# Residual sums of the middle recurrent layer on GpSimd instead of VectorE, the third layer's sums one loop index later

### What is the reference?

```python
# x: (64, 32, 128) = batch, steps, width; cond: (64, 128); float32
x = x + differential_attention(cond, x)      # per batch entry, 32 x 32 scores
x = x + lstm(x, h0=cond, L1_Wx, L1_Wh, L1_b)
x = x + rnn(x, h0=cond, L2_Wx, L2_Wh, L2_b)  # h = tanh(h @ Wh + x_t @ Wx + b)
x = x + lstm(x, h0=cond, L3_Wx, L3_Wh, L3_b)
# lstm step: a = x_t @ Wx + b + h @ Wh
#   i, f, o = sigmoid(a0), sigmoid(a1), sigmoid(a2); g = tanh(a3)
#   c = f * c + i * g; h = o * tanh(c)
```

### What was edited?

The two sums of layer two leave VectorE's list, where they stood behind layer one's hidden state, and go to GpSimd's. There they come after layer one's pair sum and ahead of layer three's. Each waits for its own step (h2_r), and the even one also for layer one's sum of the pair. The loop has one index more and each sum of layer three stands one index later; the order of layer one's and layer three's sums among themselves stays.

```diff
+            def sum2(t):
+                pool.wait_ge(h2_r, t + 1)
+                if t % 2 == 0:
+                    pool.wait_ge(L1.sum_r, t // 2 + 1)
+                nc.gpsimd.tensor_tensor(x_run[:, t, :], x_run[:, t, :], h2[:, t % 2, :], ALU.add).then_inc(sum2_r, 1)
+
-            for k in range(NP + 1):
+            for k in range(NP + 2):
+                if 0 <= k - 1 < NP:
+                    sum2(2 * k - 2)
+                    sum2(2 * k - 1)
+                if 0 <= k - 2 < NP - 1:
+                    sum3(k - 2)
                 if k < NP:
                     sum1(k)
-                if 0 <= k - 1 < NP - 1:
-                    sum3(k - 1)
...
-            def sum2(t):
-                if not 0 <= t < S:
-                    return
-                dve.wait_ge(h2_r, t + 1)
-                nc.vector.tensor_tensor(x_run[:, t, :], x_run[:, t, :], h2[:, t % 2, :],
-                                        ALU.add).then_inc(sum2_r, 1)
-
...
-                sum2(a - 2)
-                sum2(a - 1)
                 cell_terms(L3, a - 3)
```

### What did one profiled run look like?

The page is one execution under the profiler, slowest core; times in us unless marked ns, Lnnn a source line. Parts: engine busy times, 40 slices in busy tenths (PEclk is TensorE's granted clock), DMA queues, the critical chain, the costliest instruction groups (busy, mean ns, idle before and its releaser), DMA issues.

```text
span 111.5 us, 3970 instructions
## 1 busy us (share of the span) xinstructions
PE 101.4 (91%) x1466; PEld 86.1 (77%) x1466; DVE 86.0 (77%) x440; ACT 68.8 (62%) x347; POOL 31.5 (28%) x65
## 2 busy tenths in 40 slices
PE   6999989997989999999999999999999999896850
PEld 2556649996868898988989898898988989684620
DVE  0007997986888898989889898988989889895451
ACT  4174786973356686765768666686765768674420
POOL 7889468500101203031230303203031230303110
PEclk9999999999999999999999999999999999999997
DMA  2889100000000001010001000010010000000000
GB/s 65 250 253 389 67 0 0 0 3 6 0 3 9 0 24 28 1 29 3 24 0 32 24 6 24 0 32 21 3 29 1 24 9 26 24 6 24 0 24 24
DMA packets 4019, 4.13 MB, mean 37 GB/s; under 512 B 448, under 2 KB 3232, under 8 KB 4000
## 3 DMA queue, kind: packets, MB, share of 16 engines
q1 hardware_dynamic: 3712, 3.76, 10.8%
q10 hardware_dynamic: 288, 0.13, 0.4%
HBM read 2.84 MB, written 1.05 MB: 35 GB/s over the span
## 4 chain that ended last, share of the span: by engine, by line
DVE 55%; PE 29%; ACT 8%; issue 5%; DVEq 0%
DVE ig_fc L619 14%; DVE bank L625 12%; DVE hlo L658 6%; PE bank L807 5%; DVE h L639 5%; DVE hhi L631 5%; ACT gates L348 4%; PE bank L792 4%; DVE x_run L651 4%; PE bank L892 3%; PE bank L754 3%; DVE h2lo L645 3%; PE bank L731 3%; PE bank L801 2%; ACT bank L357 2%
## 5 line engine op out<-in xcount | busy, mean ns | idle before, releaser
L792 PE MATMUL bank<-x_run,WXs 128*128 128x128 f32 x256 | 38.2, 285 | 0.6 <-DVE x_run L651 0.6
L792 PEld LDWEIGHTS bank<-x_run,WXs 128*128 128x128 f32 x256 | 32.3, 192 | 1.4 <-DVE x_run L651 1.0
L348 ACT ACTIVATE gates<-bank 128x128 f32<-128x128 f32 x64 | 17.8, 278 | 13.3 <-PE bank L807 11.9
L619 DVE TENSOR_TENSOR ig_fc<-gates,bank 128x128 f32<-128x128 f32 x64 | 18.3, 286 | 8.0 <-ACT bank L357 7.4
L801 PE MATMUL bank<-hhi,WHhi 128*128 128x64 f16 x248 | 23.0, 193 | 1.1 <-DVE hhi L631 1.1
L254 POOL TENSOR_TENSOR x_run<-x_run,h 128x128 f32<-128x128 f32 x15 | 7.4, 491 | 56.3 <-DVE h L639 56.3
L801 PE MATMUL bank<-hhi,WHlo 128*128 128x64 f16 x248 | 22.7, 193 | 0.0
L373 ACT ACTIVATE bank<-bank 128x64 f32<-128x64 f32 x64 | 13.3, 208 | 11.8 <-DVE bank L625 9.6
L801 PEld LDWEIGHTS bank<-hhi,WHhi 128*128 128x128 f16 x248 | 17.6, 97 | 2.9 <-DVE hhi L631 2.1
L807 PE MATMUL bank<-hlo,WHhi 128*128 128x64 f16 x248 | 17.8, 194 | 1.7
L801 PEld LDWEIGHTS bank<-hhi,WHlo 128*128 128x128 f16 x248 | 16.9, 98 | 0.4
(11 more groups left out here) (100 smaller groups left out, 161.6 us busy)
## 6 DMA issues: line engine op xcount, KB each, us to landing
out<-x_run SPq DMA_DIRECT2D x16, 64.0 KB, 1.6
xT<-xT_in SPq DMA_DIRECT2D x3, 256.0 KB, 6.1
WH<-wh_in SPq DMA_DIRECT2D x1, 576.0 KB, 7.2
WX<-wx_in SPq DMA_DIRECT2D x1, 576.0 KB, 8.2
xT<-xT_in SPq DMA_DIRECT2D x2, 128.0 KB, 3.2
wv<-wv_in SPq DMA_DIRECT2D x1, 256.0 KB, 4.9
gb_in<-gate_bias_in SPq DMA_DIRECT2D x1, 144.0 KB, 3.9
wqk<-wqk_in ACTq DMA_DIRECT2D x2, 64.0 KB, 3.4
```

Source lines behind the costliest of these rows:

```text
L348: nc.scalar.activation(L.gates[:, 0:2, :], pair_cols(L.banks[(t // 2) % 2], 0, 2, t % 2), ACT.Sigmoid, scale=unscale).then_inc(L.if_r, 1)
L619: nc.vector.tensor_tensor(L.igfc[:, :, :], L.gates[:, 0:2, :], L.g_and_c, ALU.mult).then_inc(L.igfc_r, 1)
L792: last = mm(bank[L.banks[p % 2]][:, g * PB:(g + 1) * PB], WXs[:, L.w0 + g, :], x_of(p), start=False, stop=False, skip_group_check=True)
```

### What were the times without the change?

| what | value |
|---|---|
| time, median of 3 | 113.59 us |
| the profiled execution's own time | 113.3 us |
| its span in the trace | 111.5 us |
| PE busy | 101.4 us (91%) |
| DVE (VectorE) busy | 86.0 us (77%), 440 instructions |
| ACT (ScalarE) busy | 68.8 us (62%) |
| POOL (GpSimd) busy | 31.5 us (28%), 65 instructions |
| DVE sum of layer two, L651, 32 times | 218 ns median, first at 32.3, last at 103.2 us |
| two successive turns, start of the sums at L651 | 60.35 and 65.13 us |
| granted TensorE clock, mean | 0.994 |

### What did the forecast say?

Each 4.79 us turn was taken as bound by two recurrences sharing VectorE, TensorE and ScalarE. Sum: 113.59 - 0.2 (first turn) + 0.08 (last turn) = 113.5 us; predicted 113.45 us, 8 in 10 between 113.0 and 114.1.

### Did it help?

New time over old: 1.0059, so slower.

The changed kernel took 114.51 us (median of six, 113.77 to 114.86), the kernel before 113.45 us beside it; the ratio is 1.0059 with a 95% interval of [1.0033, 1.0085]. So it is slower by about 0.6%, and lies outside the forecast range of 113.0 to 114.1 us. The profiled execution took 114.4 us, its span is 112.6 us.

What follows compares the result with a forecast made beforehand.

Steps and rivals of the forecast that it cites:

- The sums fill a wait, 0 us per turn won: In each turn VectorE makes the two middle-layer sums while awaiting ScalarE's tanh; removing them gains 0 us per turn.
- GpSimd is in time for TensorE, 0 us per turn lost: In each turn GpSimd's second sum ends near 65.5 us, TensorE wants it at about 65.65 us; no loss.
- The strongest way to a slower kernel: GpSimd's sum takes 0.49 us, signals TensorE 0.06 us late in 15 turns: 114.4 us; over 0.5% slower had chance 0.18.
- 0.2 us won in the first turn: First turn: TensorE's 0.32 us wait for the sums shrinks as GpSimd makes them earlier, partly caught by layer one; 0.2 us off.
- 0.08 us lost in the last turn: Last turn: the final sum, 0.23 us, ahead of eight matmuls on the path, is some 0.08 us longer on GpSimd.
- 113.59 - 0.2 + 0.08: Whole kernel: 113.59 us, less 0.2 us in the first turn, plus 0.08 us in the last, gives 113.5 us.
- leaves ig_fc, and all behind it, where it was: VectorE, each turn: layer three's ig_fc needs the tanh ending at 65.47 us, so removing the sums changes 0 us.

### Why was the prediction wrong?

What was forecast: 113.45 us, no change, since the sums fill a wait in every turn. What was measured: 114.51 us, ratio 1.0059 [1.0033, 1.0085].

**The main cause** is two short stalls of VectorE that belong to fixed places of its instruction list. In the changed kernel VectorE stood still for about 0.25 us at the 192nd and at the 448th instruction, without a semaphore to wait for. Before the change the 192nd was a sum that had to wait anyway and the 448th a semaphore wait, and nothing behind them started late. Taking 32 sums out of the list moved the code behind them up, and both places came to lie on a hidden state in the middle of the recurrent chain, where 0.24 and 0.25 us of it became time of the kernel. With six tiny memsets at the list's head, in a wait, and nothing else changed, both stalls were gone and the ratio to the kernel before fell from 1.0063 to 1.0022, about 0.5 us. In the other direction, 22 memsets ahead of the unchanged list, all sums on VectorE, made two such stalls appear (13 turns of 62.68 instead of 62.18 us, ratio 1.0025 [1.0000, 1.0050], and 0.51 us among runs of like granted clock), and 28 made them vanish again (62.19 us, 0.9997).

The Trainium skill, "Runtime: NRT & Kernel Launch", section "Instruction fetch mechanics", says that an engine's instructions are fetched in blocks of 256 and that the crossing of a block's end is mostly hidden. The distance of the two stalls, 256 instructions, agrees with it; the packets in this trace do not. The packets of instructions that shift along with VectorE's list are of 8,192 bytes and come every 128 instructions: in the changed kernel at 23.59, 54.24, 77.95 and 101.76 us, each within 0.7 us of places 64, 192, 320 and 448. The second and the fourth start 0.67 and 0.68 us behind the stalled instruction, but the third lies as close behind place 320, where nothing was late. That the stall is a fetch is therefore my reading and not shown; what the runs show is that it goes with the place in the list. In five of the seven different lists that were profiled (before, six memsets, 28 memsets, spare sums, six memsets with the last two sums back) the two places cost nothing: they held a semaphore wait or a sum that waits for the instruction ahead of it. In the other two (changed, 22 memsets) both held a hidden state right behind another instruction of the chain, and cost 0.25 us each.

Point by point:

- "The sums fill a wait, 0 us per turn won": right. Twelve of 13 turns take 4.78 us as before, and ig_fc of layer three, the next instruction of VectorE, still starts 0.03 us behind the tanh that it needs.
- "GpSimd is in time for TensorE, 0 us per turn lost": right. Its sum took 0.32 us (0.25 to 0.35 forecast) and in these turns TensorE does not wait for it. The strongest way to a slower kernel, a sum of 0.49 us that reaches TensorE too late in 15 turns and gives 114.4 us, was therefore the wrong one; that its time is near is luck.
- "0.2 us won in the first turn": 0.15 us, in the changed kernel's two profiles alike (10.84 against 10.99 us from the first ig_fc to that of turn 2). TensorE's wait of 0.32 us is gone.
- "0.08 us lost in the last turn": 0.11 us by the stretch behind the 13 turns with the stalls taken off (9.25 against 9.14 us); with the six memsets and the last two sums back on VectorE it was 9.16 us.
- The failed step is the sum itself, "113.59 - 0.2 + 0.08", and the sentence that taking the sums away "leaves ig_fc, and all behind it, where it was". It took an instruction off an engine's list as if only its own time and its waits counted. The missing term was +0.49 us (0.24 and 0.25 us at the two stalls).

By the traces the change is worth -0.15 + 0.24 + 0.25 + 0.11 = +0.45 us, 0.4% of 113.45 us, inside the measured interval of 0.33% to 0.85%. The 0.2 us between this and the middle of the interval stay open. Among runs of like granted clock the changed kernel, measured again, was 0.62 us slower than the kernel before and with the six memsets 0.11 us: their difference, 0.51 us, is that of the two stalls, but each is 0.1 to 0.2 us above what its trace gives (+0.45 us, and about zero). The halved clock in the last turn, below, can be a part of the 0.2 us: by the mean clock it was there in 7 of 18 runs of the changed kernel, or in 10 if three runs at 0.985 are counted, against 17 of 58 of the kernel before. It does not explain what is left among runs of like clock, and whether it hits the changed kernel more often was not settled.

### What carries over to other kernels?

When a change adds or removes instructions on an engine whose chain sets the time, look in the new trace for single turns that are longer than their neighbours, and for idle time that the profile puts down to "issue", which is to say to nothing that it knows: compare turn by turn, not only in total. If such stalls sit a constant number of instructions apart, a few idle instructions ahead of the loop can move them to where they cost nothing, as six did here, and a difference of half a per cent between two kernels should be checked for this before it is put down to the edit. Work that the chain of waits lists may still fill a wait: ask what the next instruction would have waited for without it.

### What did the runs show of the hardware?

- VectorE's stalls by place: about 0.25 us each at instructions 192 and 448, in both profiles of the changed kernel and in that of the kernel before with 22 memsets. Place 320, halfway between, showed none in any of the eight profiles, but it never held a hidden state: five times it was a semaphore wait (in the changed kernel between hlo at 77.17 and hhi at 77.32 us, the usual spacing), twice an ig_fc, once an hhi right behind a semaphore wait. So it stays open whether the stalls come every 256 instructions or every 128.
- The granted clock can halve in the last turn. By the busy times of the stretch from 104 to 108 us (busy us and count of PE, PEld, DVE, ACT and POOL, then the granted clock, the DMA share and GB/s) the kernel before had this:

```profile
104.00:108.00 4.00, 3.34 (x37) 1.86 (x35) 1.84 (x9) 1.26 (x7) 0.85 (x2) 1.00 0.06 16
```

and the second profile of the changed kernel this, where the products with x took longer:

```profile
104.00:108.00 4.00, 3.87 (x25) 2.87 (x26) 1.66 (x8) 1.16 (x7) 0.56 (x2) 0.57 0.06 16
...
104.13 1.90 PE L792 MATMUL bank<-x_run,WXs 128*128 128x128 f32 x8 [0.38 <-POOL x_run L261]
```

  0.57 means that TensorE was at the lower of its two levels, 1.2 GHz, for most of the stretch, after 62 us of turns in which it was busy for 97% of the time. Eight matmuls then took 1.90 us instead of 1.16. It is no effect of the change: the kernel before with 28 memsets had it too (2.07 us), and from the 13 turns' end to its last ig_fc it took 9.98 instead of 9.14 us. In the eight profiles of this case it was there four times, twice with the sums on VectorE and twice with them on GpSimd. These four have a mean clock of 0.976 to 0.979, the other four of 0.990 to 1.000, so the mean indicates for each unprofiled run which it was. Among 35 runs of the kernel before, the 12 with the low mean took 114.12 us on average, the 11 at 0.990 to 0.994 took 113.34 us and the 12 at 0.998 to 1.000 took 113.81 us.
- With two spare sums made on VectorE in every turn while GpSimd made a real one, the two took 0.49 us together instead of the 0.35 us of the old sums on VectorE. The Trainium skill, "SBUF — State Buffer", section on who interferes with whom, says that a VectorE instruction with two inputs in SBUF contends with a GpSimd instruction that reads it; the second of these sums agrees, with 0.36 instead of 0.22 us. But in the changed kernel hlo, with both inputs in SBUF too, ran beside GpSimd's sums 32 times and took 0.22 to 0.23 us each time, as without them. When the contention shows, these runs leave open; that both inputs of the sums were the same tile was not separated from it either.
